# Eight exponent tasks alternate between two buffers, and a third transposed score moves ahead of the weighted sums

**Profiler page.** The page is one execution under the profiler, slowest core; times in us unless marked ns, Lnnn a source line. Parts: engine busy times, 40 slices in busy tenths (PEclk is TensorE's granted clock), DMA queues, the critical chain, the costliest instruction groups (busy, mean ns, idle before and its releaser), DMA issues.

```text
span 527.8 us, 15606 instructions
## 1 busy us (share of the span) xinstructions
PE 468.5 (89%) x4865; PEld 329.7 (62%) x4865; DVE 403.1 (76%) x1287; ACT 349.8 (66%) x774; POOL 306.1 (58%) x605
## 2 busy tenths in 40 slices
PE   3789999998998988999989888999899899999991
PEld 1656555455555555555555544543899899999981
DVE  6877677788878888887897876767477776557875
ACT  5414777667777867767776864765677677777750
POOL 5514537436667667767867654553367775554542
PEclk9855999899899999989999987978999999999997
DMA  7515233232223323314314311543123342225663
GB/s 225 179 68 177 68 118 107 68 101 96 77 94 105 122 77 126 127 57 144 120 56 152 124 52 50 165 144 110 53 81 87 94 106 79 70 73 178 189 179 100
DMA packets 58736, 58.01 MB, mean 110 GB/s; under 512 B 6243, under 2 KB 48273, under 8 KB 58656
## 3 DMA queue, kind: packets, MB, share of 16 engines
q1 hardware_dynamic: 53985, 48.17, 29.9%
q0 software_dynamic: 4320, 8.47, 4.8%
q10 hardware_dynamic: 351, 0.38, 0.2%
HBM read 30.76 MB, written 26.29 MB: 108 GB/s over the span
## 4 chain that ended last, share of the span: by engine, by line
PE 66%; DVE 19%; ACT 7%; issue 4%; DMA 3%; SPq 1%; POOL 0%; ACTq 0%; DVEq 0%; POOLq 0%
PE psO L1081 15%; DVE maxs L1395 11%; PE psS L1039 9%; PE psT L1241 8%; PE psM L1252 6%; PE psO L1252 6%; PE psT L1057 5%; ACT PT L851 3%; PE psS L1241 3%; PE psM L1091 1%; PE psS L1231 1%; PE psO L1099 1%; PE psS L1043 1%; PE psS L1045 1%; DVE attn L1406 1%
## 5 line engine op out<-in xcount | busy, mean ns | idle before, releaser
L1395 DVE TENSOR_REDUCE maxs<-psS 128x1 f32<-128x384 f32 (+3 forms) x384 | 216.7, 592 | 56.3 <-PE psS L1045 55.4
L851 ACT ACTIVATE PT<-psT 128x512 f32<-128x512 f32 x320 | 173.0, 597 | 85.2 <-PE psO L1081 51.5
L1039 PE MATMUL psS<-Ks,Qs 56*128 56x128 bf16 (+3 forms) x512 | 129.3, 322 | 23.6 <-DVE maxs L1395 21.9
L638 POOL TENSOR_SCALAR_AFFINE_SELECT PT<-PT 128x512 f32<-128x512 f32 x124 | 76.4, 632 | 64.8 <-ACT PT L851 64.0
L1057 PE MATMUL psT<-Qs,Ks 59*128 59x384 bf16 (+3 forms) x512 | 105.1, 312 | 5.1 <-ACT PT L851 4.6
L749 POOL DMA_INDIRECT token_y<-Qs,y_row x71 | 70.3, 990 | 58.8 <-DVE Qs L1788 47.3
L1043 PE MATMUL psS<-later,pick 64*128 64x64 bf16 x512 | 89.0, 199 | 0.0
L1045 PE MATMUL psS<-later,pick 64*128 64x64 bf16 x512 | 87.1, 194 | 0.0
L1081 PE MATMUL psO<-PT,Vs 128*32 128x512 f32 (+3 forms) x1024 | 85.0, 476 | 0.0
L1039 PEld LDWEIGHTS psS<-Ks,Qs 56*128 56x128 bf16 x512 | 45.5, 95 | 61.9 <-DVE maxs L1395 38.0
L669 POOL DMA_INDIRECT sorted_x<-xn,place x64 | 64.2, 1002 | 34.0 <-issue 9.9
(11 more groups left out here) (261 smaller groups left out, 723.3 us busy)
## 6 DMA issues: line engine op xcount, KB each, us to landing
Qs<-q_parts SPq DMA_DIRECT2D x64, 112.0 KB
Ks<-k_parts SPq DMA_DIRECT2D x63, 112.0 KB
q_parts<-qparts SPq DMA_DIRECT2D x16, 384.0 KB, 3.6
xs_t<-sorted_x SPq DMA_DIRECT2D x71, 65.0 KB
k_parts<-kparts SPq DMA_DIRECT2D x16, 256.0 KB, 3.1
w_sb<-in_L_ffn_w SPq DMA_DIRECT2D x16, 256.0 KB
k_parts<-kparts SPq DMA_DIRECT2D x8, 384.0 KB, 2.6
x_all<-in_L_attn_x SPq DMA_DIRECT2D x8, 256.0 KB, 4.8
```

Of the source, the lines that this page charges most:

```text
L638: pool.affine_select(out=square, in_=square, compare_op=ALU.is_ge, fill=0.0, base=0, pattern=[[0, GH], [1, P]], channel_multiplier=-1).the ...
L851: act.activation(PT[:, n * T:(n + 1) * T], psT[:, bank, :], ACT.Exp).then_inc(prob_done[bank], 1)
L1039: last = pe.matmul(psS[:, bank, c0:c0 + n], Qs[r0:r0 + QK_ROWS, g, h % HH, j * P:n], Ks[r0:r0 + QK_ROWS, g, h % HH, 0:n], start=True, stop ...
L1395: dve.tensor_reduce(maxs[:, par, j, h:h + heads], src, AX_X, ALU.max).then_inc(scores_used[bank], 1)
```

**Timings so far.**

- median of three runs: 534.07 us (532.72 to 534.5)
- profiled execution, time: 529.7 us
- profiled execution, span: 527.8 us
- TensorE matmul (PE) busy: 468.5 us, 89%
- VectorE (DVE) busy: 403.1 us, 76%
- ScalarE (ACT) busy: 349.8 us, 66%
- GpSimd (POOL) busy: 306.1 us, 58%
- PE share of the chain that ended last: 66%
- DVE and ACT shares of it: 19% and 7%
- PE busy between 60 and 400 us: 310.81 of 340 us
- DVE busy between 60 and 400 us: 269.25 of 340 us
- ACT busy between 60 and 400 us: 239.98 of 340 us

**Reference program.**

```python
q = (x @ Wq).reshape(b, t, H, HD)
k = (x @ Wk).reshape(b, t, H, HD)
v = (x @ Wv).reshape(b, t, H, HD)
s = jnp.einsum('bqhd,bkhd->bhqk', q * scale, k)
causal = jnp.tril(jnp.ones((t, t), dtype=bool))
s = jnp.where(causal[None, None], s, -jnp.inf)
p = jax.nn.softmax(s, axis=-1)
o = jnp.einsum('bhqk,bkhd->bqhd', p, v).reshape(b, t, H * HD)
return o @ Wo + bo
```

**Patch.** PT grows from 10 to 18 blocks of 512 columns. The first eight exponent tasks of a step write blocks 0 to 7 in even steps and 8 to 15 in odd ones; tasks 8 and 9 keep one pair of blocks. The first exponent of step s waits for the weighted sums of step s - 2, and task 8 (no longer task 4) waits for those of step s - 1. The semaphore after the first block of sums goes. TensorE makes transposed score 2 ahead of the weighted sums, and score 3 where score 2 stood; ScalarE takes exponent 2 before it copies the heads and the shift. Three of the four normalisations of a batch move by one exponent task. Two weight buffers of the start share memory with a table of the late stage.

```diff
--- before.py
+++ after.py
@@ -115,10 +115,20 @@
     + [[(2, h, 0), (2, h + 1, 2 * P)] for h in range(0, GH, HH)]
 )
 NPROB = len(PROB_TASKS)
-PT_OF = {(i, h): n * T + c0 for n, task in enumerate(PROB_TASKS) for i, h, c0 in task}
-PT_COLS = NPROB * T
-
-NORMALISE = [(0, 9), (1, 2), (1, 4), (1, 6)]
+TWICE = 2 * GH
+PT_COLS = (TWICE + NPROB) * T
+
+
+def pt_of(s, n):
+
+    return (s % 2 * TWICE + n if n < TWICE else TWICE + n) * T
+
+
+def piece_of(s, i, h):
+
+    return next(pt_of(s, n) + c0 for n, task in enumerate(PROB_TASKS) for i_, h_, c0 in task if (i_, h_) == (i, h))
+
+NORMALISE = [(0, 9), (1, 3), (1, 5), (1, 7)]
 
 KEY_BLOCKS = (0, 1, 3, 2)
 
@@ -165,9 +175,6 @@
         std = sb("std", [P, TILES])
         rstd = sb("rstd", [P, TILES])
         lnt = sb("lnt", [P, 4, TILES])
-        wq_sb = sb("wq_sb", [P, D])
-        wk_sb = sb("wk_sb", [P, D])
-
         wv_sb = sb("wv_sb", [P, D + E])
         wo_sb = sb("wo_sb", [P, D + E])
         wqp = sb("wqp", [P, D])
@@ -261,6 +268,7 @@
 
         xsT = turned[:, E + E * FC:].rearrange("p (n d) -> p n d", n=2)
 
+        wq_sb, wk_sb = (past[:, :, :].rearrange("p n e -> p (n e)")[:, i * D:(i + 1) * D] for i in range(2))
         center, gate_rows = xs_t[:, 0, 0:P], xs_t[0:E, 1, 0:D]
         w1_t = qrest
         hT = krest
@@ -304,7 +312,7 @@
         shift_step, shift_split = sem("shift_step"), sems("shift_split", 2)
         shiftT_ready, shiftT_copied = sem("shiftT_ready"), sem("shiftT_copied")
         prob_ready, prob_done, masked = sems("prob_ready", RING), sems("prob_done", RING), sem("masked")
-        pv_first, pv_done = sem("pv_first"), sem("pv_done")
+        pv_done = sem("pv_done")
         heads_copied, headsT_ready, rsum_done, normed = (sem(n) for n in ("heads_copied", "headsT_ready", "rsum_done", "normed"))
         attnT_ready, attnT_copied, o_ready, x2_done = (sem(n) for n in ("attnT_ready", "attnT_copied", "o_ready", "x2_done"))
         out_done, pool_turn, sp_turn = sem("out_done"), sem("pool_turn"), sem("sp_turn")
@@ -631,7 +639,7 @@
                 bank, turn = prob_turn(s, max(n for n, task in enumerate(PROB_TASKS) if i in [piece[0] for piece in task]))
                 pool.wait_ge(prob_done[bank], turn + 1)
                 own_wait()
-                c0, c1 = sorted(PT_OF[i, h] for h in range(GH))[:2]
+                c0, c1 = sorted(piece_of(s, i, h) for h in range(GH))[:2]
                 apart = c1 - c0
                 first = c0 // apart * apart
                 square = PT[:, first:first + GH * apart].rearrange("p (h n) -> p h n", h=GH)[:, :, c0 - first:c0 - first + P]
@@ -845,10 +853,10 @@
                 bank, turn = prob_turn(s, n)
                 act.wait_ge(prob_ready[bank], turn + 1)
                 if n == 0:
-                    at_least(act, pv_first, s)
-                if n == GH:
+                    at_least(act, pv_done, s - 1)
+                if n == TWICE:
                     at_least(act, pv_done, s)
-                act.activation(PT[:, n * T:(n + 1) * T], psT[:, bank, :], ACT.Exp).then_inc(prob_done[bank], 1)
+                act.activation(PT[:, pt_of(s, n):pt_of(s, n) + T], psT[:, bank, :], ACT.Exp).then_inc(prob_done[bank], 1)
 
             def copy_heads(s, g):
                 act.wait_ge(pv_done, s + 1)
@@ -884,12 +892,13 @@
                 s = b * GROUPS + g
                 exps(s, 0)
                 exps(s, 1)
+                exps(s, 2)
                 if not (first and g == 0):
                     copy_heads(s - 1, (g + 3) % GROUPS)
                 if not (last and g == GROUPS - 1):
                     before = None if first and g == 0 else b - (1 if g == 0 else 0)
                     copy_shift(s + 1, before, (g + 1) % GROUPS)
-                for n in range(2, NPROB):
+                for n in range(3, NPROB):
                     exps(s, n)
                     if (g, n) in NORMALISE and b >= 2:
                         normalise(b - 2, NORMALISE.index((g, n)))
@@ -1077,11 +1086,9 @@
                         pe.wait_ge((xT_copied, q_rest, v_copied, k_rest)[g], made + 1)
                 cols = T - i * P
                 for h in range(GH):
-                    c0 = PT_OF[i, h]
+                    c0 = piece_of(s, i, h)
                     last = pe.matmul(psO[h * VW:(h + 1) * VW, i * P:T], Vs[:, g, i, h, :], PT[:, c0:c0 + cols],
                                      start=(i == KEY_BLOCKS[0]), stop=(i == KEY_BLOCKS[-1]))
-                if i == KEY_BLOCKS[0]:
-                    last.then_inc(pv_first, 1)
                 if i == KEY_BLOCKS[-1]:
                     last.then_inc(pv_done, 1)
 
@@ -1153,15 +1160,15 @@
                     pe.wait_ge(ranks_kept, b - 1)
                 if g == 3 and last:
                     pe.wait_ge(ranks_kept, b)
+                if before:
+                    probs(s, b, g, 2)
                 weighed(*KEY_BLOCKS)
 
                 if nxt:
                     turn_shift(s + 1, b + (g + 1) // GROUPS, (g + 1) % GROUPS)
                 sc(3)
-                if before:
-                    probs(s, b, g, 2)
+                probs(s, b, g, 3)
                 sc(4, 5)
-                probs(s, b, g, 3)
                 if before:
                     turn_heads(s - 1, (g + 3) % GROUPS, psO)
                 if nxt:
```

**Effect.** The kernel now needs 5.4% more time.

The kernel became slower: 561.37 us median (559.89 to 566.01) against 534.29 us, a ratio of 1.0539 with a 95% interval of 1.0465 to 1.0613. The profiled execution took 560.85 us, with a span of 558.6 us. Medians are of all executions; a ratio is estimated from the single undisturbed ones, so it is not quite the quotient of the two medians.

What follows compares the result with a forecast made beforehand. The prediction took TensorE's order of work to bound the kernel, busy for 310.81 of 340 us. Its sum was 534.1 - 6.5 - 4 + 6.8, about 530.4, taken as 531.0 us, range 523 to 541 us.

Steps and rivals of the forecast that it cites:

- ScalarE one exponent further on is worth 6.5 us: At TensorE's transposed scores, waiting for banks that exponents empty: about half of the 13.3 us would go, 6.5 us.
- A score ahead of the sums covers the masks, 4 us: At the weighted sums, waiting for masks: a transposed score ahead of them would save 4 of the 8.2 us.
- The moved matmul runs alone and costs 0.22 us a step, 6.8 us: Transposed score 2 after score 2, both of head 1, would not overlap: 0.22 us in 31 steps, 6.8 us lost.
- The way to the other side: VectorE's longer pause behind the sums is paid in full, ScalarE's relief not felt: about 541 us; chance of slower 0.31.

**Why the prediction was wrong.**

The prediction was 531.0 us (523 to 541), faster; measured were 561.4 us, 27 us slower than before. The main cause is TensorE's new order, in which transposed score 2 stands ahead of the weighted sums and transposed score 3 in its old place. That order alone, put into the kernel before, took it from 530.8 to 552.1 us; the alternating buffers alone left it at 531.2 us. The order costs in two ways. Each step gets longer at the full clock, some 9 us in all (42.51 against 41.37 us in four steps, with both kernels' waits filled by repeated matmuls). The rest, about two thirds, is TensorE's clock: the attention stage had 71 us at the half clock where it had 32 us, which is worth up to 19.5 us. Filling the waits with repeated matmuls brought the changed kernel from 561.4 to 546.5 us, with 31 us at half clock.

**"ScalarE one exponent further on is worth 6.5 us."** This failed. The exponents did start earlier: in the changed kernel three of them run before and during the sums. Then ScalarE waits until TensorE brings more. ScalarE's part of the timeline after the sums that started at 230.92 us (start, us, instruction, idle time before it and its releaser):

```profile
230.53 1.57 ACT L859 ACTIVATE PT<-psT 128x512 f32<-128x512 f32 x3
233.35 0.60 ACT L864 ACTIVATE Os<-psO 128x512 f32<-128x512 f32 x1 [1.24 <-PE psO L1090]
...
234.32 0.57 ACT L859 ACTIVATE PT<-psT 128x512 f32<-128x512 f32 x1
...
236.34 0.60 ACT L859 ACTIVATE PT<-psT 128x512 f32<-128x512 f32 x1 [1.06 <-PE psT L1066]
```

The last line is exponent 4, 5.42 us after the start of the sums. In the kernel before it also began 5.42 us after its sums, which started at 175.06 us:

```profile
180.48 0.60 ACT L851 ACTIVATE PT<-psT 128x512 f32<-128x512 f32 x1 [0.59 <-PE psT L1057]
```

It had waited 0.59 us there instead of 1.06. The head start turned into a wait, and TensorE's waits for exponents rose from 13.3 to 19.6 us (8.7 + 4.6, then 13.0 + 6.6).

**"A score ahead of the sums covers the masks, 4 us."** This failed on a misread row. The sums of 2.91 us at 226.02 us in the chain of before were taken for sums held up by a mask. Their first 2.3 us, in the kernel before (start and end, length, then busy us and instructions of TensorE, its weight load, VectorE, ScalarE and GpSimd, granted clock, DMA share, GB/s):

```profile
225.95:228.25 2.30, 2.30 (x26) 0.77 (x28) 1.58 (x8) 0.50 (x2) 1.77 (x6) 0.72 0.27 86
```

TensorE was busy for all of it and the granted clock was 0.72, so they were partly at the half clock; the trace of before already held blocks of 4.42 to 4.47 us at 0.50. The wait of the sums for masks did not fall either, it went from 8.2 to 9.3 us.

**"The moved matmul runs alone and costs 0.22 us a step, 6.8 us."** The mechanism held, and the size was near: 10.10 us became 10.32 in one kind of step, against some 9 us in all for the 6.8 forecast. With the heads of the first four transposed scores reordered so that it follows a matmul on the other half of the rows, that step took 9.97 us. That is more than the 0.22 us of one matmul, as the reordering changes the neighbours of all four; the term had also left out that transposed score 3 now stands behind score 3, both of head 3. The Trainium skill, "TensorE: Matmul & The Clock Gate", section "Why this matters for your kernels", says that matmuls with few rows run concurrently when their row groups differ; the 9.97 us against 10.32 agree with that, as far as a reordering of four can show it. Missing from the term too was the ring of three banks. Transposed score 2 needs the bank of exponent 9 of the step before. The changed kernel's timeline just ahead of the sums at 241.50 us, ScalarE and TensorE:

```profile
239.98 0.66 ACT L795 ACTIVATE qparts<-qrest 128x512 bf16<-128x512 f32 x1
...
240.50 1.60 ACT L859 ACTIVATE PT<-psT 128x512 f32<-128x512 f32 x3
...
241.18 0.39 PE L1066 MATMUL psT<-Qs,Ks 59*128 59x512 bf16 x1 [0.45 <-ACT PT L859]
...
241.50 0.71 PE L1090 MATMUL psO<-PT,Vs 128*32 128x512 f32 x4
```

ScalarE makes a split of the queries first, then exponent 9; only when that is done does the score start, after 0.45 us of idle TensorE, and the sums behind it. That kind of step went from 9.90 to 10.58 us, once in a batch; the idle time alone is 0.45 of the 0.68 us. In the kernel before, transposed score 2 stood behind the sums, and the sums could begin before that exponent's mask was ready, because the block it belongs to comes last among them.

**What the sum left out: the clock.** This is the step that failed by most. Every term was priced at the full clock, with none for how often it falls. Between the fifth and the twenty-fifth block of sums the kernel before took 204.76 us and the changed one 225.86. Five times 1.14 us, 5.7 us, is the order at full clock; the other 15.4 us are put down to the clock. It falls to 0.50 mostly 1 to 2.5 us ahead of the sums, where TensorE waits for one maximum after another in pauses of at most 0.9 us, or just as they begin, and it comes back 3 to 7 us later. So the densest work of a step, the 32 fp32 matmul instructions of the sums, is run at half speed, in 4.42 instead of 2.29 us. The Trainium skill, "TensorE: Matmul & The Clock Gate", section "A second HAM failure mode: psum-queue depth-cycling", describes a kernel whose clock swings between its levels because TensorE pauses briefly between groups of matmuls on alternating PSUM banks. This trace agrees in what it shows: the granted clock falls 13 times in the attention stage, and the plain scores wait for their banks (25.0 us, 66 times, at most 0.9 us). That these pauses are what tips the clock is not shown by it.

**The way to the other side** was given as VectorE's longer pause, ending at 541 us. Its mechanism is nearer to what happened: the relief on ScalarE's side was not felt, and VectorE's wait for a score grew by 27.9 us, from 47.1 to 75.0, with its busy time unchanged. Its size was wrong: it priced the pause at 6.8 us and held no term for the clock either.

Not settled: what tips the clock in one step and not in another. Two stretches of 5 us of the changed kernel, at the same place of two steps of the same kind (columns as for the first 2.3 us above):

```profile
121.94:126.94 5.00, 4.31 (x57) 2.54 (x55) 4.64 (x16) 3.55 (x9) 1.43 (x3) 1.00 0.32 110
165.50:170.50 5.00, 4.31 (x57) 2.55 (x55) 4.64 (x16) 3.55 (x9) 2.94 (x5) 0.98 0.38 129
```

TensorE ran the same 57 matmuls in both and was busy for 4.31 us. After the first it kept its clock, and the sums at 128.40 us ran at full speed. At the end of the second it fell, and the sums at 172.44 us took 4.42 us. Shown is that the time at half clock grows with TensorE's new order (from 32 to 59 us) and that filled waits cut it (from 71 to 31 us). That the reason is the same work spread over longer steps is argued, not shown.

**What to carry to other kernels.**

Before a piece of work is moved ahead of the densest stretch of the busiest engine, look at what buffer it needs and who empties it: an in-order engine hands that wait to everything behind it. An engine that starts earlier gains nothing where its next input comes from the bottleneck at the same time as before. Where TensorE's clock already swings in the kernel before, a forecast needs a term for it. Here 9 us of longer steps were joined by about twice as much from the clock.

**What the runs showed of the hardware that was not expected.**

More matmuls made the kernel faster: with three of ten transposed scores made twice the time fell from 561.4 to 546.5 us, as the half clock went from 71 to 31 us and 7 blocks of sums ran at it instead of 13.

The same does not pay everywhere. In the kernel before, the same with five of the ten brought the half clock from 32 to 15.5 us, worth up to 8 us, but left the time the same within its interval (0.9929 to 1.0025). Four steps, one of each kind, had grown from 40.56 to 41.37 us together at the full clock, some 6 us in all, so by this estimate the repeated matmuls cost most of what the clock gave back. How dear the half clock is outside the sums was not measured.
